# A two-layer cross-attention and MLP kernel: another start of the first batch, other sequences of loads, splits and row statistics

### Which function is being tuned?

```python
# layer 0: the context is normalised, the rows are not
a = layer_norm(ctx, ln_gamma, ln_beta)
Q, K, V = x @ Wq.T, a @ Wk.T, a @ Wv.T          # 16 heads of 32
attn = softmax(where(mask, Q K^T * 32**-0.5, -inf))
x = x + tanh(gate) * (attn @ V) @ Wo.T
# layer 1: the rows are normalised, the context is not
y = layer_norm(x, ln1_w, ln1_b)
q, k, v = y @ q_w + q_b, ctx @ k_w + k_b, ctx @ v_w + v_b
attn = softmax(where(mask, q k^T * 32**-0.5, float32_min))
x = x + (attn @ v) @ cproj_w + cproj_b
# MLP
x = x + gelu(layer_norm(x, ln2_w, ln2_b) @ fc_w + fc_b) @ proj_w + proj_b
```

### What was edited?

In slot -1 another table, FIRST_WORK, orders the projections of the first batch: keys K0 and K1, then the query, K2, V0 and V1 (before: the query, V0, K0, V1, K1, K2). Weights of layer 0 are loaded and split in the order k, q, v, o (before q, v, k, o) and the context is loaded ahead of the rows; o is split in slot 0. In layer 1 the order is q, k, v, with k split in steps 2 and 3 of slot 15 (before 7 and 8). SyncE issues each mask's load ahead of the context's, the row statistics of layer 1 are at steps 6, 7 and 9 (before 8, 9 and 10), and the MLP's first loads are the last that slot 29 issues. In slots 31 and 32 the reciprocal stands behind the masking of the next head, and the turns of the MLP's first rows are at steps 3, 6, 9 and 12 (before 3, 5, 6 and 7). load_x, load_context, load_mask, load_res and stack_q hold the DMAs that stood in the slot's body.

```diff
-FIRST_CONTEXT_USE = WORK.index(next(item for item in WORK if item[:3] == ("V", 0, 1)))
+FIRST_WORK = (WORK[0], WORK[1], ("K", 0, 1, {4: 12}), ("K", 1, 1, {5: 12}), WORK[3], ("Q", 0, 1, {6: 12}),
+              ("K", 2, 1, {7: 12}), ("V", 0, 1, {9: 12}), ("V", 1, 1, {10: 12}))
+FIRST_QT_AT = 8
...
-X_STATS_AT, X_AGGR_AT, X_SCALE_AT = 8, 9, 10
+X_STATS_AT, X_AGGR_AT, X_SCALE_AT = 6, 7, 9
...
-SPLIT_AT = {(-1, 1): (0, "q", 0), (-1, 2): (0, "q", 1), (-1, 3): (0, "v", 0), (-1, 4): (0, "v", 1),
-            (-1, 5): (0, "k", 0), (-1, 6): (0, "k", 1), (-1, 13): (0, "o", 0), (-1, 14): (0, "o", 1),
-            (14, 9): (1, "q", 0), (14, 10): (1, "q", 1), (15, 4): (1, "v", 0), (15, 5): (1, "v", 1),
-            (15, 7): (1, "k", 0), (15, 8): (1, "k", 1), (16, 9): (1, "o", 0), (16, 10): (1, "o", 1)}
+SPLIT_ORDER = (("k", "q", "v", "o"), ("q", "k", "v", "o"))
+SPLIT_AT = {(-2, 13): (0, "k", 0), (-2, 14): (0, "k", 1), (-1, 3): (0, "q", 0), (-1, 4): (0, "q", 1),
+            (-1, 5): (0, "v", 0), (-1, 6): (0, "v", 1), (0, 5): (0, "o", 0), (0, 6): (0, "o", 1),
+            (14, 9): (1, "q", 0), (14, 10): (1, "q", 1), (15, 2): (1, "k", 0), (15, 3): (1, "k", 1),
+            (15, 4): (1, "v", 0), (15, 5): (1, "v", 1), (16, 9): (1, "o", 0), (16, 10): (1, "o", 1)}
...
 FIRST_SCALE_AT = {(NS - 1, 1): (0, 1), (NS - 1, 2): (2, 3)}
+FIRST_T_AT = {3: 0, 6: 1, 9: 2, 12: 3}
...
+def work_of(s):
+
+    return FIRST_WORK if s.at == -1 else WORK
...
+def qt_at(n):
+
+    return FIRST_QT_AT if n.at == 0 else QT_AT
...
-    return 2 * (4 * layer + WN.index(name) + 1)
+    return 2 * (4 * layer + SPLIT_ORDER[layer].index(name) + 1)
...
             def body(s):
                 n, m, z = s.step(1), s.step(2), s.step(-1)
+                if s.at == -2:
+                    load_context(n, m)
+                    weights(0, "k")
+                    constants()
+                    load_x(n, m)
+                    weights(0, "q")
+                    return
+                if s.at == -1:
+                    weights(0, "v")
+                    load_mask(n)
+                    load_x(n, m)
+                    load_context(n, m)
+                    for g in (0, 1):
+                        stack_k(n, g)
+                    stack_q(n)
+                    stack_k(n, 2)
+                    weights(0, "o")
+                    constants1()
+                    return
                 if s.at == 14:
                     weights(1, "q")
                 if m.real:
-                    at_least(sp, xT_made, n.n + 1)
-                    if m.layer == 1:
-                        at_least(sp, x_stored, 16 * (m.b + 1))
-                    sp.dma_start(x_in[:, :], row3(a["x"] if m.layer == 0 else hidden, m.b)).then_inc(x_loaded, 16)
-                if s.at == -1:
-                    weights(0, "k")
+                    load_x(n, m)
+                if n.real:
+                    at_least(sp, mask_ready, n.n)
                 if s.real:
                     stack_k(s, G - 1)
-                if s.at == 15:
+                if n.real:
+                    load_mask(n)
+                if m.real:
+                    load_context(n, m)
+                if s.at == 14:
                     weights(1, "k")
-                if n.real:
-                    at_least(sp, mask_ready, n.n)
-                if m.real:
-                    if m.layer == 0:
...
-                if s.at == -2:
-                    weights(0, "q")
-                    constants()
-                    weights(0, "v")
-                if s.at == -1:
-                    weights(0, "o")
-                    constants1()
-                if s.at == 29:
-
-                    for i in (0, 1):
-                        mlp_start.load_piece(sp, a, i, w_stage)
...
-                    sp.wait_ge(x_stored, 16 * (B + MG))
-                    mlp_start.load_rows(sp, hidden, 0)
-                if s.at == 14:
                     weights(1, "v")
                 if s.at == 15:
                     weights(1, "o")
...
-                    sp.dma_start(res[:, :], row3(a["x"] if s.layer == 0 else hidden, s.b)).then_inc(res_loaded, 16)
+                    load_res(s)
                 if n.real:
 
+                    stack_q(n)
                     for g in range(G - 1):
                         stack_k(n, g)
+                if s.at == 29:
+
+                    for i in (0, 1):
+                        mlp_start.load_piece(sp, a, i, w_stage)
+                    for dst, src in ((mlp_start.ln_g, a["ln2_w"]), (mlp_start.ln_b, a["ln2_b"]), (mlp_start.f_bias, a["fc_b"]), (mlp_start.p_bias, a["proj_b"])):
...
+                    sp.wait_ge(x_stored, 16 * (B + MG))
+                    mlp_start.load_rows(sp, hidden, 0)
...
-                    if s.at == NS - 1 and h in T_AT:
-                        if T_AT[h] == 0:
+                    if s.at == NS - 1 and h in FIRST_T_AT:
+                        if FIRST_T_AT[h] == 0:
...
+                        mlp_start.turned_to_hi(act, side, 0, FIRST_T_AT[h])
...
-                    if y.real:
-                        dve.wait_ge(exp_done, H * y.n + hh + 1)
-                        dve.reciprocal(p_rec[:, hh % 4:hh % 4 + 1], p_sum[:, hh % 4:hh % 4 + 1]).then_inc(rec_done, 1)
+                    if y.real and s.at < NS - 1:
+                        one_over_sum(y, hh)
                     if s.real:
 
                         dve.tensor_tensor_reduce(out=p[:, h % 4, 0:S], in0=scores[0:T, h % 2, 0:S], in1=mask_add[:, s.odd, :],
                                                  scale=-SCALE, scalar=BIG, op0=ALU.add, op1=ALU.min,
                                                  accum_out=p_min[:, h % 4:h % 4 + 1]).then_inc(masked, 1)
-
-                    if s.at == NS - 1 and h - 1 in T_AT:
-                        mlp_start.turned_to_32(dve, side, 0, T_AT[h - 1])
+                    if y.real and s.at >= NS - 1:
+                        one_over_sum(y, hh)
+
...
-                    kind, k, ahead, _ = WORK[i]
+                    kind, k, ahead, _ = work_of(s)[i]
```

More of the change, by code:

```diff
@@ L50 @@
         ("K", 1, 1, {13: 11, 14: 1}), ("K", 2, 1, {14: 10, 15: 2}))
-assert all(sum(steps.values()) == 3 * C for _, _, _, steps in WORK)
-FIRST_CONTEXT_USE = WORK.index(next(item for item in WORK if item[:3] == ("V", 0, 1)))
+FIRST_WORK = (WORK[0], WORK[1], ("K", 0, 1, {4: 12}), ("K", 1, 1, {5: 12}), WORK[3], ("Q", 0, 1, {6: 12}),
+              ("K", 2, 1, {7: 12}), ("V", 0, 1, {9: 12}), ("V", 1, 1, {10: 12}))
+assert all(sum(steps.values()) == 3 * C for _, _, _, steps in WORK + FIRST_WORK)
 O_END = next(max(steps) for kind, _, _, steps in WORK if kind == "O")
+FIRST_QT_AT = 8
 PV_AT = {7: 0, 11: 1, 15: 2, 2: 3}
@@ L125, in chunks_at, with first_context_use @@
     return (T_AT[h],) if h in T_AT else ()
+def work_of(s):
+    return FIRST_WORK if s.at == -1 else WORK
+def first_context_use(s):
+    return next(i for i, item in enumerate(work_of(s)) if item[2] == 1 and item[0] != "Q" and min(item[3]) == min(
+        min(other[3]) for other in work_of(s) if other[2] == 1 and other[0] != "Q"))
+def qt_at(n):
+    return FIRST_QT_AT if n.at == 0 else QT_AT
 def work_bank(s, i):
@@ L133, in ended @@
 def ended(s, h):
-    for i, (kind, k, ahead, steps) in enumerate(WORK):
+    for i, (kind, k, ahead, steps) in enumerate(work_of(s)):
         if max(steps) == h and s.step(ahead).real:
@@ L274, in stack_k, with stack_q, load_x, load_context @@
                     sp.dma_start(dst.bitcast(F32), src[:, g, :].bitcast(F32)).then_inc(k_stacked[g], 16)
+            def stack_q(n):
+                at_least(sp, qT_done, n.n + 1)
+                for part, src in enumerate((qT_hi, qT_lo, qT_hi)):
+                    sp.dma_start(q_st[HD * part:HD * (part + 1), n.odd, :, :, :].bitcast(F32), src[:, :, :].bitcast(F32)).then_inc(q_stacked, 16)
+            def load_x(n, m):
+                at_least(sp, xT_made, n.n + 1)
+                if m.layer == 1:
+                    at_least(sp, x_stored, 16 * (m.b + 1))
+                sp.dma_start(x_in[:, :], row3(a["x"] if m.layer == 0 else hidden, m.b)).then_inc(x_loaded, 16)
+            def load_context(n, m):
+                if m.layer == 0:
+                    at_least(sp, cT_made, C * n.n + C)
+                    sp.dma_start(ctx_in[:, :, :], a["ctx"][bass.ds(m.b, 1), :, :, :].rearrange("o k p d -> p (o k) d")).then_inc(ctx_loaded, 16)
+                else:
+                    at_least(sp, cT_made if n.layer == 0 else cT_done, C * n.n + C)
+                    sp.dma_start(ctx_cols[:, :, :], a["ctxT"][bass.ds(m.b, 1), :, :, :].rearrange("o c p s -> p (o c) s")).then_inc(ctx_loaded, 16)
+            def load_mask(n):
+                sp.dma_start(mask8[:, :], a["mask"][bass.ds(n.b, 1), :].broadcast_to([T, S])).then_inc(mask_loaded, 16)
+            def load_res(s):
+                sp.dma_start(res[:, :], row3(a["x"] if s.layer == 0 else hidden, s.b)).then_inc(res_loaded, 16)
             def body(s):
```

(64 more changed lines are left out.)

### Where does the old version spend its time?

How to read it: one execution, slowest core, us unless ns; L and a number is a source line. 1 busy time by engine, 2 the same in 40 slices (tenths; PEclk the granted TensorE clock), 3 DMA queues, 4 the chain that set the end, 5 groups by cost and what they waited for, 6 DMA issues and landing times. The chain is left out here.

```text
span 1490.7 us, 32657 instructions
## 1 busy us (share of the span) xinstructions
PE 1418.5 (95%) x10688; PEld 1232.2 (83%) x10688; DVE 908.0 (61%) x2844; ACT 879.9 (59%) x2219; POOL 248.2 (17%) x291
## 2 busy tenths in 40 slices
PE   5799999999999998999999999999979799999998
PEld 4688888888888886888888888888868599999998
DVE  4577777777777777676676666667648454232311
ACT  4577777776777677576666666666637454232322
POOL 2122222222222222121221111111111101010100
PEclk9999999999999999999999999999989699999999
DMA  7677777777777788777777777777776270202010
GB/s 194 119 125 121 114 123 122 122 122 122 121 115 114 125 163 163 127 129 130 124 124 123 114 125 123 123 123 122 116 144 95 55 214 1 67 1 66 0 45 22
DMA packets 113086, 163.76 MB, mean 110 GB/s; under 512 B 14590, under 2 KB 84222, under 8 KB 113022
## 3 DMA queue, kind: packets, MB, share of 16 engines
q1 hardware_dynamic: 113022, 162.93, 62.1%
HBM read 62.23 MB, written 9.83 MB: 48 GB/s over the span
## 5 line engine op out<-in xcount | busy, mean ns | idle before, releaser
L417 ACT ACTIVATE p<-p,p_min 100x361 f32<-100x361 f32 x512 | 306.3, 598 | 264.3 <-DVE p_min L518 260.3
L738 PEld LDWEIGHTS turned<-ident,p 100*121 100x121 f32 x1536 | 223.3, 187 | 62.4 <-DVE p L576 31.3
L738 PE MATMUL turned<-ident,p 100*121 100x100 f32 x1536 | 255.7, 276 | 18.9 <-DVE p L576 18.7
L518 DVE CUSTOM_DVE_ANT_0 p<-scores,mask_add 100x361 f32<-100x361 f32 x512 | 265.1, 518 | 7.5 <-PE scores L681 7.5
L472 ACT COPY pT<-turned 121x300 f32<-121x300 f32 x512 | 208.5, 407 | 70.1 <-PE turned L738 69.0
L576 DVE TENSOR_SCALAR p<-p,p_rec 100x361 f32<-100x361 f32 x512 | 246.0, 480 | 0.0
L515 DVE RECIPROCAL p_rec<-p_sum 100x1 f32<-100x1 f32 x512 | 82.2, 161 | 254.5 <-PE scores L681 231.6
L681 PE MATMUL scores<-k_st,q_st 96*100 96x362 f32 x512 | 201.0, 392 | 16.6 <-issue 9.2
L622 PE MATMUL work<-turned_hi,wk_hi 128*128 128x362 f32 x512 | 170.6, 333 | 3.5 <-DVE wk_lo L495 3.5
L622 PE MATMUL work<-turned_lo,wk_hi 128*128 128x362 f32 x512 | 170.4, 333 | 0.0
L622 PE MATMUL work<-turned_hi,wk_lo 128*128 128x362 f32 x512 | 169.3, 331 | 0.0
(11 more groups left out here) (161 smaller groups left out, 2886.8 us busy)
## 6 DMA issues: line engine op xcount, KB each, us to landing
k_st<-kT_hi SPq DMA_DIRECT2D x256, 181.0 KB, 5.8
k_st<-kT_lo SPq DMA_DIRECT2D x128, 181.0 KB, 7.0
q_st<-qT_hi SPq DMA_DIRECT2D x64, 200.0 KB, 5.7
ctx_in<-in_ctx SPq DMA_DIRECT2D x16, 726.0 KB
ctx_in<-in_ctxT SPq DMA_DIRECT2D x16, 726.0 KB
q_st<-qT_lo SPq DMA_DIRECT2D x32, 200.0 KB, 5.6
hidden<-x_out SPq DMA_DIRECT2D x32, 200.0 KB
stage<-in_fc_w SPq DMA_DIRECT2D x8, 512.0 KB, 6.8
```

The costliest lines, as they stand in the source:

```text
L417: act.activation(p[:, h % 4, 0:S], p[:, h % 4, 0:S], ACT.Exp, bias=p_min[:, h % 4:h % 4 + 1], scale=-1.0, accum_out=p_sum[:, h % 4:h % 4 + ...
L518: dve.tensor_tensor_reduce(out=p[:, h % 4, 0:S], in0=scores[0:T, h % 2, 0:S], in1=mask_add[:, s.odd, :], scale=-SCALE, scalar=BIG, op0=ALU ...
L738: last = pe.transpose(turned[0:KR, hh % 2, k * T:(k + 1) * T], p[:, hh % 4, k * KR:(k + 1) * KR], ident[0:T, 0:T])
```

### How fast was the old version?

| | |
|---|---|
| time, median of 3 | 1490.99 us (1488.23 to 1493.7) |
| the profiled execution's own time | 1492.56 us |
| its span | 1490.7 us |
| TensorE busy | 1418.5 us, 95% |
| VectorE busy | 908.0 us, 61% |
| ScalarE busy | 879.9 us, 59% |
| GpSimd busy | 248.2 us, 17% |
| mean granted TensorE clock | 0.982 |

### What happened to the run time?

Change in run time: -1.6%.

The changed kernel takes 1468.43 us (median of 4 runs, 1464.22 to 1471.02) beside 1492.35 us of the kernel before (median of 4): a ratio of 0.9841, 95% interval 0.9823 to 0.986, some 24 us less. The profiled executions differ by a little more, 1490.7 and 1462.4 us of span, since the one of the changed kernel is its fastest.

A forecast was written before the change was run, and what follows sets the result against it. TensorE, busy 95% of the span, was taken to bound the kernel, so only idle could be won: 12, 6, 4 and 2 us sum to 24 us, giving 1467 us, 8 times in 10 between 1460 and 1476.

The forecast's parts named there:

- 12 us in layer 1: Layer 1: with the mask loaded ahead of the context, VectorE's wait for x_rs and TensorE's for p go; 12 us.
- 6 us in the first batch: First batch: keys first, their stacking starts near 27 us, the query's ends last, near 40 us; 6 us won.
- 4 us where the layer changes: Layer change: the 3.5 us wait for wk_lo goes, as it is split five steps earlier; 4 us with lower-clock cost.
- 2 us at the MLP's start: MLP's start: of 3.4 us of waits for p, the later reciprocal and spread turns may save 2.
- And a step between aggregation and scaling: Layer 1 row statistics: this step, together with the earlier mask load, should remove the wait for x_rs; 12 us jointly.

### Why was the prediction right in its sum and wrong in its terms?

The forecast was 1467 us, 24 us less, from four terms: 12 us in layer 1, 6 us in the first batch, 4 us where the layer changes, 2 us at the MLP's start. The time is 1468.43 us, 24 us less. That the sum came out is luck. The first term was too small, the second at the upper end of what the traces show, the third wrong in its sign, the fourth near in size but not by the wait that it named, and a fifth effect, of 10 us, was given no term; the errors cancel.

- **Layer 1, the main cause.** The forecast said that GpSimd computes x_rs, the factor that scales each row, behind a mask that is loaded late, behind the context's load, and that an earlier load removes VectorE's wait. That is what happened, and it is the main cause of the faster time: with the mask's load moved alone the kernel took 1470.8 us, 19.7 less than the 1490.5 of the kernel before, and its slots of layer 1 33.5 us in place of 34.6. The size was off: 12 us were read from 13.2 us of idle in a window of 13 slots. VectorE waits for x_rs in 16 slots, 14 to 29 (52.8 us in all), and in slots 17 to 28 TensorE's idle fell by 10.1 us and its busy time by another 3.0.
- **"And a step between aggregation and scaling".** This was given a share in the cause. It has none that the runs show: with the mask early and the old steps the slots already took 33.5 us, and with the steps moved and the mask left late the kernel took 1551.7 us, 61 us more. Of these, 52 us fall in slots 17 to 28: 30 us of idle time, and 22 us of busy time at a granted clock of 0.94 in place of 1.00. Moving a waiting instruction ahead of what it waits for only makes the engine stop sooner, together with all that is written behind it. In slot 14 the new steps still leave VectorE a wait of 2.4 us for x_rs, which the old steps with the mask early do not have.
- **Where the layer changes.** The forecast took the 3.5 us wait for wk_lo (the low part of the keys' weights) as won, 4 us in all, and asked nothing of what the earlier load of Wk pushes back. This step failed, in its sign: slot 14, where the weights of layer 1 are loaded, grew by 9.6 us, with TensorE idle for 9.99 us ahead of the first scores of slot 15. With Wk loaded and split as before, and all else changed, the kernel took 1460.2 us, 8 us less than the changed one. The order of the four staging buffers makes Wv wait for the split of Wq, SyncE stands 7.9 us, and the stacking of queries and keys is issued behind it and behind 1 MB of Wv. In the changed kernel the last part of the first keys was issued 5.0 us later in the slot than in that one and took 4.5 us longer to land (10.9 us in place of 6.4), which is the 9.5 us by which the idle time grew. Whether the slower landing comes of the traffic of Wv or of the stacking DMAs, which then follow each other without a pause, was not taken apart.
- **The MLP's start.** The forecast priced the 3.4 us of waits for p, of which the later reciprocal and the spread turns were to save 2. With these two alone the stretch from slot 30 to the MLP is 1.8 us shorter in the trace, but the waits for p rose, from 3.4 to 4.2 us, and so the step failed in its mechanism: the idle time stayed at 10 us, and the busy time fell by 2.0 us at a granted clock of 0.83 in place of 0.81. Two kernels in which this part was left alone have the stretch within 0.5 us of this one, so its gain is not shown. But the diff also moved the MLP's first loads behind slot 29's stacking DMAs, and this was given no term. It is the second largest gain: alone it takes the kernel from 1490.5 to 1480.3 us. In the trace of the kernel before it stood in the same stretch as the 13.2 us, as one idle of TensorE ahead of its scores, 9.2 us, put down to "issue", and the forecast did not price it. The last of the keys' stacking DMAs lands at 1108.7 us, 15.3 us after its issue, when the scores start; with the MLP's loads behind it, it lands in 4.7 us.
- **The first batch.** The forecast had the keys' stacking start near 27 us and the query's end last, near 40. The keys' is issued at 26.0 us, and the first scores start at 41.45 us, 5.3 us earlier than before, after 2.38 us of waiting for the query's: the mechanism held. What the 6 us left out is that the split of Wo now falls into slot 0, which gives back 2.5 of the 6.5 us by which it starts earlier: behind one half of that split (1.21 us on VectorE) TensorE's second wait for turned is 1.81 us in place of 0.68, and over the slot the granted clock is 0.95 in place of 0.99. Over six traces of the old start and two of the new one slot 1 starts 3.8 us earlier. With the first batch put back and all else changed, the kernel took 1470.54 us, 2.1 us more than the changed one, which is not clear of the scatter.

The parts tried alone, mask 19.7, MLP loads 10.2, Wk -8.2, first batch 2.1 and the end 1.8 us (this one from a trace), add up to 25.6 us; 23.9 were measured. Each of the first four is good to some 4 us either way, so this says only that no large part is missing.

The Trainium skill, DMA: Bandwidth & Descriptors, "Queues, rings and completion order", states that SyncE has one ring on each of the 16 DMA engines, and that each DMA engine consumes the descriptors of a ring in ring order. What the traces show fits this: issued behind the MLP's loads, the keys' low part took 15.3 us to land, and 4.7 us with those loads moved behind it. And the Trainium skill, Perfetto Trace Analysis, "DMA Instruction — HWDGE (DVE, Sync)", says that the data movement lies outside the window that the profiler gives a DMA. The trace agrees: ahead of the 9.2 us gap the issues of the query's stacking take 0.6 to 1.3 us in the timeline, and they land 7.0 to 16.7 us after they were issued.

### What carries over to other kernels?

In a kernel that issues all its DMAs from one in-order engine, price a moved load by what it pushes back as well as by what it brings forward: the short DMAs that the next stage stands on go first, and a load that has to wait for a buffer goes behind all that does not. A long idle stretch of the bounding engine that the profile puts down to "issue" is to be looked up among the DMAs issued in the 20 us ahead of it, above all when it stands at the first use of a stacked or loaded buffer: the issue of the last of them plus its time to landing gave the end of both long gaps here to within 0.1 us. And a wait that recurs in each slot is to be counted over all slots in which its cause acts, with the busy time that falls with it.

### What did the runs show of the hardware?

- With the row statistics moved and the mask left late, TensorE idled 3.3 to 3.4 us once in each of slots 17 to 28. Behind 7 of these 12 idles the transposes took 0.93 us, behind the other 5 0.56 to 0.74, and the granted clock over the twelve slots was 0.94. In the kernel before, where each of these slots idled 0.8 to 0.9 us, it was 1.00.
- During the two long gaps, 9.2 and 10.0 us, the granted clock was 0.59 and 0.60 in the mean, and the matmuls behind them took 0.51 us, at the lower level of 1.2 GHz, in place of 0.33 at 2.4 GHz.
- A stacking DMA of 181 KB that landed in 4.7 us took 15.3 us when 1.8 MB of other loads, and the query's stacking behind them, were issued within the 11 us ahead of it.
- The first scores of the same start of the kernel varied from 45.37 to 49.02 us between six traces, so a single pair of traces gives the start no better than to some 3 us.
